# Biases and residuals written into the PSUM banks by ScalarE and VectorE, with products accumulated on top

**Trace summary.** One profiled execution on the slowest core, in us unless ns is written; L12 is line 12 of the kernel. 1 busy time (PEld: TensorE's weight loads), 2 busy tenths in 40 slices (PEclk: granted clock), 3 DMA queues, 4 the chain that ended last, 5 costly groups with the idle time before them and its releaser, 6 DMA issues.

```text
span 125.0 us, 2576 instructions; the slowest of 8 cores (123.8 to 125.0 us)
## 1 busy us (share of the span) xinstructions
PE 116.7 (93%) x886; PEld 109.3 (87%) x886; DVE 88.1 (71%) x294; ACT 75.9 (61%) x189; POOL 42.2 (34%) x69
## 2 busy tenths in 40 slices
PE   6998799999999999999997999999999997999980
PEld 6996699999999999988995978789898996999970
DVE  0087366436998899848759989899998886886022
ACT  4443676675663789756963958777583913873330
POOL 6032577661943610025635333240513061000011
PEclk9999999999999999999999999999999999999999
DMA  3899999634899995000000000000000000000001
GB/s 108 168 328 309 311 339 238 228 124 140 271 275 302 317 317 200 0 0 3 5 3 0 0 0 3 0 5 0 3 0 0 5 0 0 0 0 5 0 0 42
DMA packets 2463, 12.65 MB, mean 101 GB/s; under 512 B 273, under 2 KB 657, under 8 KB 2194
## 3 DMA queue, kind: packets, MB, share of 16 engines
q1 hardware_dynamic: 2450, 12.49, 32.7%
HBM read 12.36 MB, written 0.13 MB: 100 GB/s over the span
## 4 chain that ended last, share of the span: by engine, by line
PE 77%; DMA 8%; DVE 5%; issue 2%; ACT 2%; SPq 2%; POOL 1%; POOLq 0%
PE bank L469 12%; PE bank L368 10%; PE bank L373 9%; PE bank L369 9%; DMA expert<-in_expert 8%; PE bank L610 4%; PE bank L641 3%; PE bank L617 3%; PE bank L585 3%; PE bank L378 2%; PE bank L666 2%; PE bank L362 2%; PE bank L694 2%; PE bank L700 1%; PE bank L667 1%
## 5 line engine op out<-in xcount | busy, mean ns | idle before, releaser
L356 POOL TENSOR_TENSOR rs<-mv,minus_half 128x1 f32<-128x1 f32 (+1 forms) x18 | 10.3, 583 | 51.6 <-DVE mv L332 51.6
L1114 DVE SCALAR_TENSOR_TENSOR p<-bank,router,g 128x256 f32<-128x256 f32 x32 | 15.3, 480 | 10.8 <-ACT g L823 8.8
L1335 POOL TENSOR_TENSOR w1lo<-expert,w1hi 128x512 fp32r<-128x512 f32 x14 | 17.7, 1287 | 14.0 <-ACT w1hi L769 14.0
L823 ACT ACTIVATE g<-bank,router 128x256 f32<-128x256 f32 x32 | 15.1, 474 | 12.1 <-PE bank L373 11.3
L368 PE MATMUL bank<-x1hi,w1hi 128*128 128x256 f32 x60 | 19.6, 326 | 0.9 <-ACT g L823 0.9
L469 PE MATMUL bank<-expert,p 128*128 128x128 f32 x128 | 19.3, 275 | 0.0
L373 PE MATMUL bank<-x1lo,w1hi 128*128 128x256 f32 x64 | 17.6, 283 | 0.0
L469 PEld LDWEIGHTS bank<-expert,p 128*128 128x128 f32 x128 | 17.0, 191 | 0.1
L369 PE MATMUL bank<-x1hi,w1lo 128*128 128x256 f32 x60 | 16.9, 282 | 0.0
L378 PE MATMUL bank<-mean_of 128*128 128x128 f32 (+1 forms) x100 | 15.0, 297 | 1.0 <-POOL st L1317 1.0
L378 PEld LDWEIGHTS bank<-mean_of 128*128 128x128 f32 x100 | 14.0, 214 | 1.0 <-POOL st L1317 1.0
(11 more groups left out here) (212 smaller groups left out, 287.4 us busy)
## 6 DMA issues: line engine op xcount, KB each, us to landing
expert<-in_expert SPq DMA_DIRECT2D x7, 768.0 KB, 10.2
tern<-in_tern SPq DMA_DIRECT2D x1, 2816.0 KB, 19.5
att_w<-in_att_w SPq DMA_DIRECT2D x1, 1536.0 KB, 11.0
late<-in_late SPq DMA_DIRECT2D x1, 887.5 KB, 16.5
expert<-in_expert SPq DMA_DIRECT2D x1, 512.0 KB, 6.7
first<-in_first SPq DMA_DIRECT2D x1, 256.0 KB, 3.3
second<-in_second SPq DMA_DIRECT2D x1, 256.0 KB, 3.2
expert<-in_expert SPq DMA_DIRECT2D x1, 256.0 KB, 7.6
```

The costliest lines, as they stand in the source:

```text
L356: nc.gpsimd.tensor_tensor(rs[:, t:t + n], mv[:, 1, t:t + n], minus_half[:, 0:n], ALU.pow).then_inc(steps.sem, 1)
L823: nc.scalar.activation(g[:, s % 2, :], gate_bank[s % 2][:, 0:N], ACT.Gelu_apprx_tanh, bias=router[:, at:at + 1]).then_inc(moe_gelu, 1)
L1114: nc.vector.scalar_tensor_tensor(out=p[:, e % 2, j, :], in0=up_bank[s % 2][:, 0:N], scalar=router[:, at:at + 1], in1=g[:, s % 2, :], op0=A ...
L1335: nc.gpsimd.tensor_tensor(w1lo[:, e % W1SETS, half], expert[:, e % SLOTS, EXPERT["w1"]][:, half], w1hi[:, e % W1SETS, half].bitcast(F32), ...
```

**Starting point.**

| | us |
|---|---|
| Time before, median of 3 runs | 126.32 (126.11 to 126.78) |
| Profiled execution, its own time | 126.74 |
| Its span, slowest core | 125.0 (cores 123.8 to 125.0) |
| PE busy | 116.7 (93%) |
| VectorE busy | 88.1 (71%) |
| ScalarE busy | 75.9 (61%) |
| GpSimd busy | 42.2 (34%) |
| Time chain: PE, DMA, VectorE | 77%, 8%, 5% |

**Computes.**

```python
h = gelu(layernorm(x @ Wr1 + br1)); expert_mask = top-2 softmax weights of (h @ Wr2 + br2)
for e in range(8):                                   # mixture of experts
    x1, x2 = jnp.split(x @ W1[e] + b1[e], 2, axis=-1)
    y = (x1 * gelu(x2)) @ W2[e] + b2[e]              # b2: the experts' second biases
    output = output + y * expert_mask[:, :, e][:, :, None]
...
f = gelu(h @ W1 + b1) @ W2 + b2                      # the FFN; h = layernorm(out + x) * lnA_g + lnA_b
return layernorm(f + h, ln2_g, ln2_b)                # the FFN's residual
...
x = _layernorm(x + _L1_ffn_ref(x, ...), axis=-1)     # ternary FFN and the last residual
```

**Change tried.** The bias product of the mixture, with the transposes of the weights that it needs, is taken out. Instead ScalarE copies each expert's second bias into the expert's half bank, at chosen steps, and the down products accumulate on it. To let products accumulate from the first one, banks are first written once with a product of zeros. The biases come to the chip spread over all 128 partitions: two of eight in the router's load, six in a load of their own behind expert 2's. The FFN's bias and residual are set by VectorE with two multiplications and two additions, after a product of zeros, and GpSimd adds the shift and the bias ahead of it. The last residual is copied by VectorE. The splits of the ternary weights on VectorE are placed anew, and the four copies around the first transposes become two of double width.

```diff
@@ -35,7 +35,8 @@
 FREED = {5: 2, 6: 3, 7: 4}
-BIAS_AT = 4
+SET_AT = {0: 0, 1: 1, 2: 8, 3: 10, 4: 12, 6: 20, 5: 21, 7: 26}
+EARLY = 2
 LAG = 2
@@ -63,7 +64,7 @@
 ROUTER = Cols(("wr1", R), ("br1", R), ("r_g", 1), ("r_b", 1), ("wr2", E), ("number", E),
-              ("e_b1", 2 * FC * E), ("e_b2", D))
+              ("e_b1", 2 * FC * E), ("e_b2", EARLY * D))
 EXPERT = Cols(("w1", 2 * F), ("w2", FC * D))
@@ -71,9 +72,9 @@
             ("head21", HEADS), ("headmask", D), ("cos_t", T * D), ("sin_t", T * D), ("cosF", N), ("sinF", N),
-            ("ln2_g", D), ("ln2_b", D), ("w3_s", D))
+            ("ln2_g", D), ("ln2_b", D), ("w3_s", D), ("f_gain", D), ("f_shift", D), ("f_b2", D))
 ATT = Cols(*[(f"{i}{w}", n) for i in range(L) for w, n in (("kv", 2 * D), ("q", D), ("qsw", D))], ("f_w1", F), ("f_w2", F))
-ROWS = Cols(("kv", L * 2 * D), ("f_b2", D))
+ROWS = Cols(("kv", L * 2 * D))
...
@@ -266,16 +270,16 @@
         mix_pe = Steps(sem("mix_pe"), ("k", T), ("q", T), ("v", T), ("mean", 1), ("T", T))
-        mix_act = Steps(sem("mix_act"), ("k2", T), ("k", T), ("q2", T), ("x1hi", T), ("x1F", T))
+        mix_act = Steps(sem("mix_act"), ("k2", T), ("k", T), ("q2", T), ("x1hi", 1), ("x1F", 1))
         mix_vec = Steps(sem("mix_vec"), ("clipk", 1), ("clipq", 1), ("kv", T), ("q", T),
-                        *norm_steps(before=("gated", "sum")), ("x1lo", T))
+                        *norm_steps(before=("gated", "sum")), ("x1lo", 1))
         mix_pool = Steps(sem("mix_pool"), ("rk", 1), ("rq", 1), ("rstd", 1))
         w1_hi, w1_lo, first_lo, one_row = sem("w1_hi"), sem("w1_lo"), sem("first_lo"), sem("one_row")
-        route_pe = Steps(sem("route_pe"), ("h", 1), ("hT", 1), ("logit", 1), ("wT", 1), ("b2", 1))
-        route_act = Steps(sem("route_act"), ("gelu", 1), ("lead", 1), ("wT", 1))
+        blank_set, b2_got, y_set = sem("blank_set"), sem("b2_got"), sem("y_set")
+        route_pe = Steps(sem("route_pe"), ("h", 1), ("hT", 1), ("logit", 1), ("blank", 1))
+        route_act = Steps(sem("route_act"), ("gelu", 1), ("lead", 1))
         route_vec = Steps(sem("route_vec"), ("hidden", 1), ("stats", T), ("aggr", T), ("norm", T), ("best", T), ("which", T),
-                          ("less", 1), ("whichf", 1), ("first", T), ("apart", T), ("both", T), ("twice", T), ("weight", 1),
-                          ("acc", 1))
+                          ("less", 1), ("whichf", 1), ("first", T), ("apart", T), ("both", T), ("twice", T), ("weight", 1))
         route_pool = Steps(sem("route_pool"), ("rstd", 1))
...
@@ -378,13 +382,14 @@
-        k0_bank, v0_bank, q0_bank, mean_bank, x1_bank = bank[0:2], bank[2:4], bank[4:6], bank[6], [bank[3], bank[2]]
+        k0_bank, v0_bank, q0_bank, mean_bank, x1_bank = bank[0:2], bank[2:4], bank[4:6], bank[6], bank[2]
         gate_bank, up_bank, route_bank = bank[4:6], bank[6:8], bank[2]
         y_bank[E - 1][T - 1] = route_bank[:, 0:D]
+        set_order = list(SET_AT)
         turn_bank = [bank[4], bank[3]]
@@ -421,6 +426,8 @@
                 sp.dma_start(expert[:, e % SLOTS, :], a["expert"][e]).then_inc(expert_got[e], 16)
+                if e == EARLY:
+                    sp.dma_start(e_b2[:], a["e_b2"]).then_inc(b2_got, 16)
             sp.dma_start(att_w[:], a["att_w"]).then_inc(att_got, 16)
@@ -434,16 +441,19 @@
+            pe.wait_ge(blank_set, 1)
+            for b in (bank[0], bank[1], bank[3]):
+                nc.tensor.matmul(b[:], blank[:, 0:P], blank[:], start=True, stop=True)
             pe.wait_ge(set_pool.sem, set_pool.after("mean_of"))
-            stay_warm(up_bank[1], 7)
+            stay_warm(up_bank[1], 4)
             pe.wait_ge(first_got, 16)
             for t in range(T):
-                nc.tensor.matmul(k0_bank[t][:, 0:D], xF[:, tile(t)], wkv[:, 0:D], start=True, stop=True).then_inc(mix_pe.sem, 1)
+                nc.tensor.matmul(k0_bank[t][:, 0:D], xF[:, tile(t)], wkv[:, 0:D], start=False, stop=True, skip_group_check=True).then_inc(mix_pe.sem, 1)
             pe.wait_ge(second_got, 16)
             for t in range(T):
-                nc.tensor.matmul(v0_bank[t][:, 0:D], xF[:, tile(t)], wkv[:, D:2 * D], start=True, stop=True).then_inc(mix_pe.sem, 1)
+                nc.tensor.matmul(v0_bank[t][:, 0:D], xF[:, tile(t)], wkv[:, D:2 * D], start=(t == 0), stop=True, skip_group_check=(t > 0)).then_inc(mix_pe.sem, 1)
             stay_warm(up_bank[1], 2, P // 4)
@@ -451,29 +461,26 @@
             stay_warm(up_bank[1], 12)
-            turn(pe, mix_pe, x1_t, x1_bank, mix_vec)
+            turn(pe, mix_pe, x1_t, [x1_bank] * T, mix_vec)
                 e, j = divmod(s, FC)
-                if j == 0 and e in FREED:
-                    pe.wait_ge(moe_acc, T * (ADDED.index(FREED[e]) + 1))
-                if s == FC * (E - 1):
-                    pe.wait_ge(route_vec.sem, route_vec.after("acc"))
+                if j == 0:
+                    pe.wait_ge(y_set, set_order.index(e) + 1)
                 if s == 0:
                 at = EXPERT["w2"].start + j * D
-                apart = e == E - 1
                 for t in range(T):
                     mm = nc.tensor.matmul(y_bank[e][t], p[:, e % 2, j, tile(t)], expert[:, e % SLOTS, at:at + D],
-                                          start=(j == 0 and (t == 0 or apart)), stop=(j == FC - 1 and (t == T - 1 or apart)))
+                                          start=False, stop=(j == FC - 1 and (t == T - 1 or e == E - 1)), skip_group_check=True)
                     if j == FC - 1:
                 pe.wait_ge(router_got, 16)
-                pe.wait_ge(mix_act.sem, mix_act.after("x1F", T - 1))
+                pe.wait_ge(mix_act.sem, mix_act.after("x1F"))
                 for t in range(T):
@@ -493,18 +500,10 @@
-            def route_weights():
+            def route_blank():
+
                 pe.wait_ge(route_vec.sem, route_vec.after("weight"))
-                for t in range(T):
-                    mm = nc.tensor.transpose(route_bank[0:E, N + t * P:N + (t + 1) * P], wts[:, t, :], ident)
-                mm.then_inc(route_pe.sem, 1)
-
-            def route_bias():
-
-                pe.wait_ge(route_act.sem, route_act.after("wT"))
-                for t in range(T):
-                    mm = nc.tensor.matmul(route_bank[:, tile(t)], wT[:, tile(t)], router[0:E, ROUTER["e_b2"]], start=True, stop=True)
-                mm.then_inc(route_pe.sem, 1)
+                nc.tensor.matmul(route_bank[:, 0:D], blank[:, 0:P], blank[:, 0:D], start=True, stop=True).then_inc(route_pe.sem, 1)
...
@@ -679,8 +678,10 @@
                     pe.wait_ge(vec.sem, vec.after("z"))
+                    pe.wait_ge(tern_hi, 1)
                     for t in range(T):
-                        nc.tensor.matmul(down_bank[t][:, 0:D], ones[0:1, :], rows[0:1, ROWS["f_b2"]], start=True, stop=False)
+                        mm = nc.tensor.matmul(down_bank[t][:, 0:D], blank[:, 0:P], blank[:, 0:D], start=True, stop=True)
+                    mm.then_inc(down_blank, 1)
                 turn(pe, m, xhat, turn_bank, vec, warm=q_bank[0])
@@ -694,10 +695,11 @@
             for t in range(T):
-                nc.tensor.matmul(down_bank[t][:, 0:D], hF[:, tile(t)], ident, start=False, stop=False)
+                pe.wait_ge(down_set, t + 1)
                 for c in range(FC):
                     pe.wait_ge(ffn_act.sem, ffn_act.after("gelu", t * FC + c))
-                    mm = nc.tensor.matmul(down_bank[t][:, 0:D], ffh[:, c, tile(t)], fw2[:, c, :], start=False, stop=(c == FC - 1))
+                    mm = nc.tensor.matmul(down_bank[t][:, 0:D], ffh[:, c, tile(t)], fw2[:, c, :], start=False, stop=(c == FC - 1),
+                                          skip_group_check=True)
                 mm.then_inc(ffn_pe.sem, 1)
@@ -734,16 +736,13 @@
                     mm.then_inc(ter_pe.sem, 1)
-                if name == "h1":
-
-                    for t in range(T):
-                        pe.wait_ge(ter_act.sem, ter_act.after("h1", t))
-                        nc.tensor.matmul(ty_bank[t][:, 0:D], ident, x3_t[:, t, :], start=True, stop=False)
             pe.wait_ge(w3_scaled, 1)
             for t in range(T):
+                pe.wait_ge(ter_vec.sem, ter_vec.after("x3", t))
                 for k in range(FC):
                     pe.wait_ge(ter_act.sem, ter_act.after("h2", k))
-                    mm = nc.tensor.matmul(ty_bank[t][:, 0:D], h2[:, k, tile(t)], w3[:, k, :], start=False, stop=(k == FC - 1))
+                    mm = nc.tensor.matmul(ty_bank[t][:, 0:D], h2[:, k, tile(t)], w3[:, k, :], start=False, stop=(k == FC - 1),
+                                          skip_group_check=True)
                 mm.then_inc(ter_pe.sem, 1)
@@ -770,12 +769,10 @@
             split_w1(0, 1)
-            for t in range(T):
-                act.wait_ge(mix_pe.sem, mix_pe.after("T", t))
-                nc.scalar.copy(x1hi[:, tile(t)], x1_bank[t][:, tile(t)]).then_inc(mix_act.sem, 1)
-            for t in range(T):
-                act.wait_ge(mix_vec.sem, mix_vec.after("x1lo", t))
```

(95 more changed lines are left out.)

**After the run.** The kernel now needs 1.2% less time.

| | before | after |
|---|---|---|
| Time, median | 126.56 us (126.11 to 126.83) | 124.94 us (124.86 to 125.17) |
| Profiled execution | 126.74 us | 124.86 us |
| Its spans by core | 123.8 to 125.0 us | 122.6 to 123.0 us |

The ratio is 0.9878 (95% interval 0.9856 to 0.9900): the change takes off about 1.6 us, or 1.2%.

What follows compares the result with a forecast made beforehand. PE was taken to bound the kernel where the change acts (busy 38.33 of 39.25 us). The terms 0.8 + 0.25 + 0.44 - 0.3 = 1.2 us off gave 125.1 us, between 124.5 and 126.2.

Steps and rivals of the forecast that it cites:

- 0.8 us in the mixture: Mixture: bias products and weight transposes leave TensorE, one short blanking product returns; 0.8 us off the end.
- 0.25 us in the FFN: FFN: the two residual products (0.22 us each) go, half of that gain lost to VectorE; 0.25 us off.
- 0.44 us in the last stage: Last stage: the residual products go and the whole 0.44 us is kept.
- 0.3 us lost at the start: Start: the router's load grows by 64 KB ahead of expert 1, whose transfer ends 0.3 us later.
- Work off TensorE's chain: Mixture, 13.75 to 53.00 us: bias products taken away at 0.64 us, the two weight transposes at 0.22 us.
- The opening product that came back: Mixture: one short blanking product is added on TensorE, estimated at 0.06 us.
- the copies on ScalarE: Mixture: ScalarE gets the bias copies, at no stated cost, being busy only 27.12 of 39.25 us.
- the 384 KB load of the biases: Mixture, strongest slower case: shared DMA engines make ScalarE's splits 1 to 2 us late; 127.0 us; slower has chance 0.08.
- VectorE's four operations: FFN: about 0.33 us each ahead of the splits; VectorE free at about 99.3, first down products end near 98.9.
- the FFN's bias products: FFN: 0.64 us of product goes, but the normalised tile came at 95.19 anyway; worth 0.15 us at most.
- VectorE's later casts: Last stage: hidden layer's high parts come near 112.9 instead of 111.80, before PE wants them at 113.30; no loss.

**Why the prediction was right, and which of its terms were not.**

The forecast was 125.1 us with a range of 124.5 to 126.2; 124.94 us was measured. Its sum, 1.2 us off, was made of 0.8 us in the mixture, 0.25 us in the FFN, 0.44 us in the last stage and 0.3 us lost at the start. The direction and the cause held. That the time came within 0.2 us is partly luck: 1.62 us were measured, the time before was 126.32 us in the forecast and is 126.56 us in the comparison, and of the terms the mixture was too large, the start had the wrong sign on the slowest core, and the FFN and the last stage were too small.

**The main cause.** The time fell because products left TensorE's chain, in three stages, and nothing that took their place was waited for as long. Putting the last residual alone back on TensorE cost 0.60 us (125.54 us), putting the FFN's bias and residual alone back cost 0.58 us (125.52 us), and keeping only these two parts, with mixture and start as before, left 0.48 us (125.42 us). These add up to 1.66 us, and 1.62 us were measured. The rival, that most of the gain is made at the start, is ruled out by the last of the three: with the old start the kernel still was about 1.15 us faster than before. How the other 0.48 us divide between mixture and start no run shows; in the traces the mixture gains on every core, and the median core loses at the start.

**Work off TensorE's chain counts in full, as forecast.** The stage before was TensorE's: 38.33 of 39.25 us busy. The step with the mixture's bias products took 1.99 to 2.00 us and the one with the transposes 1.37 to 1.39 us, where an ordinary step takes 1.17 us, on all eight cores. So the two cost 0.82 and 0.21 us; the forecast had 0.64 us, the products' own time in the chain, and 0.22 us.

**Mixture: 0.8 us forecast, 0.53 us measured on the slowest core.** Three terms were off. The bias products were worth 0.18 us more than was put. The opening product that came back cost 0.10 us instead of 0.06. And the copies on ScalarE were put at nothing, because ScalarE was busy for only 27.12 of 39.25 us: that was the wrong argument, since a mean says nothing of one copy. The copy that fills a bank must wait until VectorE has read it; here ScalarE waited 0.46 us for VectorE, its copy ran from 39.40 to 39.78 us, TensorE's weight load waited for it, and a group of down products took 0.71 us instead of 0.44, a loss of 0.27 us. Together that is 0.82 + 0.21 - 0.10 - 0.27 = 0.66 us. This is what the stage gained on every core without faster steps: from the first down products to the mixture's end 37.02 to 37.03 us before and 36.36 to 36.38 us after. The slowest core of the kernel before ran its first seven steps at 1.15 instead of 1.17 us, some 0.12 us in all, which leaves about 0.53 us; why single cores do that is open. That the 384 KB load of the biases would leave TensorE without weights did not come: it was busy for 39.04 of 39.25 us.

**Start: the forecast's 0.3 us for a later expert 1 did not come, and a cost that it had not named did.** The 64 KB more ahead of expert 1 can't be seen: its landings, read from the trace, lie between 12 and 13.2 us on the eight cores before (median 12.3) and between 12 and 13.0 us after (median 12.4). What came instead are the three products that open the banks. They stand in the place of three of the seven warming products, and the queue ahead of the first products is 3.15 us long as before. But it begins at 1.44 us instead of 0.98, because the opening products need zeros that VectorE has just written. The first products so began at 4.59 us on all cores, against 4.1 to 4.3 us before. The joined copies of the first transposes take another 0.1 us: the first mixture product comes 1.05 us behind the transposes instead of 0.94. With one warming product fewer the first products began at 4.16 us, which shows that the queue holds them. The first mixture product moved from 11.3 to 12.0 us, core by core, to 11.9 to 12.2 us.

**Why that cost is not seen in the time.** The metric is the slowest core. Before, TensorE waited 0.9 us on two cores because ScalarE had waited for expert 1, and at most 0.24 us on the others; the product behind that wait came at 14.63 and 14.79 us on the two and at 13.57 to 14.19 us on the others. After, all eight are at 14.13 to 14.63 us: every core now starts about when the latest of them had its data. So the median core lost 0.5 us at the start (14.0 to 14.5 us) and won it back in the mixture; up to the mixture's end it gained only 0.2 us (52.0 to 51.9 us), and the slowest one 0.8 us (52.7 to 51.9 us), as the traces of all eight cores have it. The 0.28 us that the slowest core gained at the start are a matter of when expert 1 landed: from ScalarE's cast of its weights to that product it is 1.57 us both before (13.22 to 14.79 us) and after (12.94 to 14.51 us). With the old mixture and start, three of four executions had their slowest core at 123.6 to 123.8 us and the fastest at 122.6 to 122.7 us.

**FFN: 0.25 us forecast, 0.44 us measured in the stage.** It was a term of the right sign, mis-sized. I had put VectorE's four operations at 0.33 us each, in all 1.3 us, and so its splits' end at 99.3 us, 0.4 us behind the first down products; half of the 0.44 us that the residual's products take was to be lost by that. They took 0.90 us, since a pair took 0.49 us, and VectorE idled 0.32 us before the first down products were done: nothing was lost. With the old form put back, the span from first up product to first ternary product was 8.56 us again, against 8.12 us, on all eight cores. That the FFN's bias products were worth 0.15 us at most held: 0.07 us up to the first up product, although they stood with 0.64 us in the chain. The normalised tile that the next products need came only 0.16 us before they were done (95.19 and 95.35 us), so without them the chain runs over VectorE instead.

**Last stage: 0.44 us forecast, 0.66 us measured.** That VectorE's later casts cost nothing held. Beyond the four products of 0.44 us, the 48 products behind them went faster: about 0.1135 us each instead of 0.118 (groups 1.36 us apart instead of 1.42). Putting the four products back, with VectorE's new order kept, brought the stage from 14.01 back to 14.67 us, exactly that of before, and all eight cores show the same.

**What makes the change possible.** The Trainium skill, page "PSUM — Partial Sum Buffer", section "The four PSUM rules", says that writes of VectorE and ScalarE neither set nor clear the bits by which a bank adds or overwrites, and that a later product adds to their data only where an earlier product had left the bit set. That is what the opening products are for; no run here leaves them out. Their price is this kernel's: 0.46 us on the way of the first products, for the wait until the zeros are written (the three take 1.65 us of TensorE's queue, in the place of warming products), and 0.10 us for the one in the mixture.

**What to carry to other kernels.**

A bias or residual that goes through a full-width product can be written into the bank by an idle engine, if a product has opened the bank before; it pays by what the step with the products took above one without (0.44 us for a residual of two tiles, 0.82 us for bias products that show 0.64 us in the chain), and only where the bank is free early enough, since the copy has to wait for the last reader of the bank (0.27 us lost here). Count opening products in TensorE's queue, and with them the wait for what they multiply: here the three of the start could stand behind the warming products, which need no zeros, but no run tried it. With eight cores and the slowest as the metric, compare the start core by core: a delay shorter than the worst core's wait for its data costs little, and saving it gives little (0.43 us less queue, at most 0.15 us).

**What the runs showed of the hardware that was not expected.**

Products with fp32r operands, 256 columns wide, at a granted clock of 1.00 throughout, come at two spacings. In the second hidden layer they come every 0.118 us when four fp32 products (128 columns, 0.44 us) stand ahead of them, and every 0.1135 us when none does; the first layer, long after the last fp32 product, runs at 0.1135 us in both. In the ternary gate and up products, right behind transposes, the spacing is 0.12 us at first and 0.1135 us later; behind the residual it stayed at 0.118 us for all 48 products. Putting the fp32 products back brought the slower spacing back, on all eight cores, so in this place they cause it; by what mechanism stays open. It made 0.22 us of the 0.66 us that the last stage gained. Something else can move the spacing too: in the mixture, where four fp32 down products stand in every step, a step takes 1.17 us on most cores, but 1.15 us for seven or more steps in a row on some cores of the same program.
